# The u of a delta rule and the turn of attention heads, computed in four column groups of TensorE's array

## The chip, the core and the metric

The kernel runs on one core of a Trainium2 chip. TensorE (PE) multiplies matrices on an array of 128 x 128: a weight load (PEld) puts the stationary operand into it, and a matmul streams the moving operand through it into PSUM. VectorE (DVE), ScalarE (ACT) and GpSimd (POOL) compute on tiles of 128 partitions; SyncE (SP) issues transfers. Each engine runs its own instructions in order, and they wait for each other by semaphores that the kernel sets by hand. The metric is the time of one execution on the device in microseconds; lower is better.

## The reference

Two layers over 2 sequences of 2048 tokens of 128 features, each an attention part and a feed-forward part with a layer norm after it. The two places that matter here, cut:

```python
# first layer, second part: 8 heads of 64, queries and keys over all 2048 tokens
scores = einsum('bhid,bhjd->bhij', q * scale, k)
probs = softmax(scores, axis=-1)
attn = einsum('bhij,bhjd->bhid', probs, v)
out = einsum('bthe,bthk,ekd->btd', mask_o, attn, Wo)

# second layer, first part: delta rule in chunks of 32 tokens, 4 heads of 32
u = attn @ vc            # attn: inverse of a triangular 32 x 32 system per chunk and head
w = attn @ kbc
def step(S, x):          # over the chunks, one after another
    qi, ki, ui, wi = x
    a_loc = (qi @ ki.T) * incl_lower
    ui = ui - wi @ S
    oi = qi @ S + a_loc @ ui
    S = S + ki.T @ ui
```

## The kernel before

The program is a sequence of stages, each a function with its own tiles, semaphores and one instruction list per engine. The change touches two of them.

**attention_heads.** 16 heads (8 for each of 2 sequences), one after another; each has 4 blocks of 512 queries (QB), and each block 8 steps of 256 keys, so 32 steps a head, 512 in all. The heads between the first and the last of a sequence run in a loop whose body holds two. In a step TensorE computes a pair of tiles of maxima for a later block (`maximum`, L613, into ps_mp, which has one buffer), then the scores (L630, L631), and on every second step the products with the values for two earlier steps (`values`, L642, into ps_o, features in rows, queries in columns). VectorE reduces the maxima (L781), ScalarE takes the exponential (L730), VectorE and GpSimd each add up half of the exponentials (L796 and L888), and VectorE joins the two and folds them to 512 columns (L801, L806: `sums`). Four steps into the next block TensorE turns the finished block: `turn` waits for ScalarE's copy of ps_o (o_t) and for VectorE's sums, and for each of the 4 groups of 128 queries multiplies o_t by a matrix that adds its two halves (L651, `fold2`, 64 columns) and the sums by a column of ones (L652, one column), into the PSUM tile ps_x. The last matmul raises o_turned. VectorE then takes the reciprocals of the sums and multiplies (`normalise`, L811, L814), and GpSimd spreads the result over the five output gates (`mix`, L902) and adds it to the running sum over heads (L909; in a sequence's first head there is nothing to add to, and three of the four blocks have L902 alone). Between two turns, at fixed steps, the projections of the next head's queries and keys go through ps_x too (L595, L600); `x_free` waits for whoever read it last. After a turn comes the next step's `maximum`, which waits for VectorE's reduction of the pair before it (mp_free).

**delta_rule.** 16 tiles of 128 tokens; a tile has 4 chunks of 32, and each step of the recurrence is one chunk for both sequences and all 4 heads. GpSimd solves the triangular systems of later tiles, SyncE loads the solved blocks into `bd`, a block-diagonal matrix (4 chunks of 32 x 32) for each head and sequence. In the chunk loop TensorE forms the state's product (L1641), the outputs' first part (L1646) and the state's update (L1649); VectorE corrects ui (L1744) and masks the state (L1747). Between the third and the fourth chunk of a tile stands `values` for the next tile: for 2 sequences and 4 heads u (L1627, `bd` as weights, 128 columns, and 32 columns of b_tok streamed) and w (L1631, 32 columns of b_tok as weights, 128 columns of `bd` streamed, in the column group of the head: `tile_position=(0, h * MD)`). The fourth chunk's product with the state follows it on TensorE. ScalarE copies u and w for the next tile.

The tensors of these two places are 32-bit floats, and each of their matmuls appears in the trace as two weight loads and two matmuls.

Of the kernel before, what the change touches and what calls it, by code (L numbers as in the profile page):

```python
# [18 lines left out]
P = 128  # L19
# [8 lines left out]
H, DH, E, SEL = 8, 64, 5, 2  # L28
# [411 lines left out]
def attention_heads(nc, space, kept, lay, zo_dram, w_q, w_k):  # L440
# [15 lines left out]
    QT = QB // P  # L456
# [25 lines left out]
    sum_d, sum_p, sums = sb("sum_d", [P, 2, QB]), sb("sum_p", [P, 2, QB]), sb("sums", [P, QB])  # L482
    o_t = sb("o_t", [P, QB])
# [4 lines left out]
    fold2 = sb("fold2", [P, DH])  # L488
# [4 lines left out]
    turned_o = ps_x[:, 0:QT * (DH + 1)].rearrange("p (i k) -> p i k", i=QT)  # L493
# [48 lines left out]
    with space.block() as whole:  # L542
# [33 lines left out]
        def _(pe):  # L576
# [69 lines left out]
            def turn(head, qb):  # L646

                pe.wait_ge(o_copied, BEGUN + NQB * head.n + qb + 1)
                pe.wait_ge(d_added, BEGUN + DADDS * (NQB * head.n + qb + 1))
                for i in range(QT):  # L650
                    pe.matmul(turned_o[:, i, 0:DH], o_t[:, i * P:(i + 1) * P], fold2[:], start=True, stop=True)  # L651
                    last = pe.matmul(turned_o[:, i, DH:DH + 1], sums[:, i * P:(i + 1) * P], kept.ones[:, 0:1], start=True, stop=True)  # L652
                last.then_inc(o_turned, 1)

            def body(before, this, after):
# [398 lines left out]
MH, MD, CH = 4, 32, 32  # L1054
# [355 lines left out]
def delta_rule(nc, space, kept, lay, nt_dram, xt_dram):  # L1410
# [9 lines left out]
    NC = P // CH  # L1420
# [18 lines left out]
    bd = [sb(f"bd{s}", [P, BH, P]) for s in (0, 1)]  # L1439
    k_tok = [sb(f"k_tok{s}", [P, B, P]) for s in (0, 1)]  # L1440
    b_tok = sb("b_tok", [P, B, 2, P])
# [28 lines left out]
    def group_of(c):  # L1470
        return slice(c * CH, (c + 1) * CH)
# [18 lines left out]
    with space.block() as block:  # L1490
# [99 lines left out]
        def _(pe):  # L1590
# [29 lines left out]
            def values(i):  # L1620
                s = i % 2
                pe.wait_ge(bd_loaded[i % 2], BEGUN + 16 * NC * (i // 2 + 1))
                pe.wait_ge(t_copied, BEGUN + B * (i + 1))
                for b in range(B):
                    for h in range(MH):
                        cols = group_of(h)
                        pe.matmul(ps_t[b][:, U_AT, cols], bd[s][:, b * MH + h, :], b_tok[:, b, 1, cols], start=True, stop=True)  # L1627
                for b in range(B):
                    for h in range(MH):
                        cols = group_of(h)  # L1630
                        last = pe.matmul(ps_t[b][cols, W_AT, :], b_tok[:, b, 0, cols], bd[s][:, b * MH + h, :], start=True, stop=True,  # L1631
                                         tile_position=(0, h * MD))
                last.then_inc(uw_done, 1)
# [790 lines left out]
```

## Time and profile before

| | us |
|---|---|
| median of 3 runs | 3166.97 |
| lowest and highest run | 3162.84, 3171.18 |
| the profiled execution | 3172.62 |
| its span in the trace | 3170.9 |
| attention heads, first turn to last (265 to 1858) | 1593 |
| delta rule, first u to last product (2204 to 2520) | 316 |

The trace is that of one execution. A share of busy time is an average over stages with different limits; the rows further down are read stage by stage. A matmul's row gives its start and its whole length, and consecutive matmuls overlap, so the distance between starts is what one costs. The granted clock of TensorE has two levels here, 2.4 GHz (1.0) and 1.2 GHz (0.5); the clock of the other engines stays.

### The profile page before, as it was taken

What the parts mean: (1) busy time and instruction counts of PE and PEld (TensorE: products, weight loads), DVE (VectorE), ACT (ScalarE), POOL (GpSimd) and SP (SyncE); (2) the same over time, 40 slices, a digit from 0 to 9 for tenths busy, and PEclk for the clock granted to TensorE, in tenths of its full rate; (3) what the DMA queues carried; (4) which work ended last, traced back from release to release, by engine and by line L of the source; (5) the groups of instructions that cost most, each with busy time, mean ns of one, the idle gap of its engine ahead of it and who ended that gap; (6) DMA issues with size and microseconds to landing.
All of it is one profiled execution on the core that took longest, in us unless ns stands there. A gap on an engine that the chain in (4) does not pass through costs nothing. (4 is left out here: it accounts for less than half of the span.)

```text
span 3170.9 us, 36532 instructions
## 1 busy us (share of the span) xinstructions
PE 2538.9 (80%) x10939; PEld 1398.2 (44%) x10939; DVE 2051.6 (65%) x2698; ACT 954.7 (30%) x1501; POOL 1465.3 (46%) x858
## 2 busy tenths in 40 slices
PE   6439999999999999999999966855999797854172
PEld 5214444444444444444444444323888643323072
DVE  3478887888879987878878823463222374875234
ACT  3214444344434443344334312221111001421052
POOL 1035778777777777777777531013800000000403
PEclk9859999999999999999999967986555598875596
DMA  1100000000000000000000021004100000000412
GB/s 55 29 7 1 1 1 2 1 1 1 1 1 17 17 1 1 1 1 1 2 1 0 9 83 40 0 0 90 28 20 21 5 0 8 0 0 0 123 47 70
DMA packets 105863, 54.40 MB, mean 17 GB/s; under 512 B 49457, under 2 KB 100335, under 8 KB 105711
## 3 DMA queue, kind: packets, MB, share of 16 engines
q1 hardware_dynamic: 103663, 48.26, 5.7%
q0 software_dynamic: 2048, 4.20, 0.4%
q8 instruction: 86, 1.41, 0.2%
q14 instruction: 66, 0.54, 0.1%
HBM read 27.12 MB, written 20.97 MB: 15 GB/s over the span
## 5 line engine op out<-in xcount | busy, mean ns | idle before, releaser
L781 DVE TENSOR_REDUCE attention_heads_m_parts<-attention_heads_ps_mp 128x2 f32<-128x1024 f32 x512 | 624.4, 1219 | 253.9 <-PE attention_heads_ps_mp L613 251.0
L730 ACT ACTIVATE attention_heads_probs<-attention_heads_ps_s 128x1024 f32<-128x1024 f32 x512 | 524.4, 1025 | 820.6 <-PE attention_heads_ps_s L631 815.0
L642 PE MATMUL attention_heads_ps_o<-attention_heads_probs,attention_heads_v 128*64 128x512 f32 x2048 | 509.0, 619 | 0.0
L630 PE MATMUL attention_heads_ps_s<-attention_heads_qhh,attention_heads_khl 128*128 128x512 f32 x1024 | 463.6, 453 | 0.5 <-ACT attention_heads_probs L730 0.5
L631 PE MATMUL attention_heads_ps_s<-attention_heads_qlm,attention_heads_kh 128*128 128x512 f32 x1024 | 411.2, 402 | 0.0
L888 POOL TENSOR_TENSOR attention_heads_sum_p<-attention_heads_sum_p,attention_heads_probs 128x1024 f32<-128x1024 f32 x128 | 355.7, 2779 | 13.0 <-ACT attention_heads_probs L730 1.0
L613 PE MATMUL attention_heads_ps_mp<-attention_heads_khl,attention_heads_qhh 64*128 64x512 f32 x512 | 259.9, 508 | 80.7 <-DVE attention_heads_m_parts L781 78.9
L902 POOL TENSOR_TENSOR attention_heads_pool_tmp<-attention_heads_o_n,keep_o 128x1280 f32<-128x1280 f32 x58 | 137.7, 2374 | 333.8 <-DVE attention_heads_o_n L814 333.8
L796 DVE TENSOR_TENSOR attention_heads_sum_d<-attention_heads_sum_d,attention_heads_probs 128x1024 f32<-128x1024 f32 x128 | 287.1, 2243 | 1.6
L613 PEld LDWEIGHTS attention_heads_ps_mp<-attention_heads_khl,attention_heads_qhh 64*128 64x128 f32 x512 | 95.5, 187 | 419.8 <-DVE attention_heads_m_parts L781 297.1
L630 PEld LDWEIGHTS attention_heads_ps_s<-attention_heads_qhh,attention_heads_khl 128*128 128x128 f32 x1024 | 194.1, 190 | 152.9 <-issue 101.0
L613 PE MATMUL attention_heads_ps_mp<-attention_heads_kh,attention_heads_qhh 64*128 64x512 f32 x512 | 259.7, 507 | 0.0
L642 PEld LDWEIGHTS attention_heads_ps_o<-attention_heads_probs,attention_heads_v 128*64 128x64 f32 x2048 | 127.0, 139 | 249.9 <-issue 248.4
L631 PEld LDWEIGHTS attention_heads_ps_s<-attention_heads_qlm,attention_heads_kh 128*128 128x128 f32 x1024 | 196.5, 192 | 24.1
L909 POOL TENSOR_TENSOR big<-big,attention_heads_pool_tmp 128x1280 f32<-128x1280 f32 x58 | 194.2, 3348 | 4.6
L888 POOL TENSOR_TENSOR attention_heads_sum_p<-attention_heads_probs 128x1024 f32<-128x1024 f32 x64 | 180.1, 2815 | 27.3 <-ACT attention_heads_probs L730 27.3
L875 POOL TENSOR_TENSOR attention_heads_v<-attention_heads_v,attention_heads_pool_tmp 128x1024 f32<-128x1024 f32 x64 | 187.9, 2936 | 5.0
L801 DVE TENSOR_TENSOR attention_heads_sum_d<-attention_heads_sum_d,attention_heads_sum_p 128x1024 f32<-128x1024 f32 x64 | 151.1, 2361 | 41.8 <-POOL attention_heads_sum_p L888 40.9
L873 POOL TENSOR_TENSOR attention_heads_pool_tmp<-xv,gate_v 128x1024 f32<-128x1024 f32 x64 | 138.6, 2166 | 2.7 <-POOL attention_heads_v L873 2.2
L1167 POOL COPY big<-turned_inputs_x_n 128x256 f32 x32 | 13.4, 420 | 271.9 <-DVE turned_inputs_x_n L1121 271.9
L1744 DVE TENSOR_TENSOR delta_rule_ui<-delta_rule_ps_w,delta_rule_u 32x128 f32<-32x128 f32 x128 | 35.2, 286 | 145.2 <-PE delta_rule_ps_w L1641 138.4
L651 PE MATMUL attention_heads_ps_x<-attention_heads_fold,attention_heads_o_t 128*128 128x64 f32 x512 | 112.0, 303 | 14.4 <-DVE attention_heads_sums L806 8.2
(350 smaller groups left out, 3996.3 us busy)
## 6 DMA issues: line engine op xcount, KB each, us to landing
zo_dram<-big SPq DMA_DIRECT2D x8, 640.0 KB, 3.2
attention_output_zo_in<-zo_dram SPq DMA_DIRECT2D x16, 320.0 KB, 2.9
attention_heads_qlm<-attention_heads_m_rows SPq DMA_DIRECT2D x256, 0.5 KB
xs_dram<-route_tokens_zeros SPq DMA_DIRECT2D x1, 2560.0 KB
experts_x_in<-xs_dram SPq DMA_DIRECT2D x40, 64.0 KB, 1.8
ys_dram<-experts_y SPq DMA_DIRECT2D x40, 64.0 KB, 1.6
memory_attention_x_in<-L_attn_out_dram SPq DMA_DIRECT2D x16, 128.0 KB, 2.1
x_dram<-attention_inputs_x_n SPq DMA_DIRECT2D x16, 128.0 KB, 1.8
```

Of the source, the lines that this page charges most:

```text
L613: last = pe.matmul(ps_mp[:, c, :], qhh[rows, q * P:(q + 1) * P], high[rows, block(2 * half + c)], start=True, stop=True)
L630: pe.matmul(ps_s[:, t % 2, a, :], khl[head.s][:, keys], qhh[:, block(qb)], start=True, stop=False)
L631: last = pe.matmul(ps_s[:, t % 2, a, :], kh1[head.s][:, keys], qlm[:, block(qb)], start=False, stop=True)
L642: last = pe.matmul(ps_o[a * DH:(a + 1) * DH, :], v[head.s][:, 2 * j + a, :], probs[:, j, a, :], start=j == 0, stop=j == STEPS - 1)
L730: act.activation(probs[:, j], ps_s[:, t % 2], ACT.Exp).then_inc(exp_done, 1)
L781: dve.tensor_reduce(m_parts[:, q, 2 * half:2 * half + 2], ps_mp[:], AX.X, ALU.max).then_inc(mp_free, 1)
L796: dve.tensor_tensor(sum_d[:], probs[:, 0] if k == 0 else sum_d[:], probs[:, k + 1], ALU.add).then_inc(d_added, 1)
L801: dve.tensor_tensor(sum_d[:], sum_d[:], sum_p[:], ALU.add).then_inc(d_added, 1)
L873: ins = pool.tensor_tensor(v[head.s][:] if k == 0 else part, xv, gate, ALU.mult)
L875: ins = pool.tensor_tensor(v[head.s][:], v[head.s][:], part, ALU.add)
L888: pool.tensor_tensor(sum_p[:], probs[:, P_SLOT] if k == 0 else sum_p[:], probs[:, P_SLOT + 1 + k], ALU.add).then_inc(p_added, 1)
L909: pool.tensor_tensor(zo[:, tiles], zo[:, tiles], part, ALU.add).then_inc(z_added, 1)
```

## The change

In `turn`, each group of 128 queries is cut into four of 32. Each of the four takes 32 columns of o_t (or of the sums) as weights and its own column group of the array, and writes its own 32 rows of ps_x. All products with `fold2` come first, then all with the ones; 8 matmuls become 32, and the one semaphore stays on the last of them. In `values` of the delta rule, u is cut by chunk: the 128 columns of `bd` become four weights of 32 columns, each in the column group of its chunk; 8 matmuls become 32. w stays as it was. Over the program the turn's matmuls go from 512 to 2048 and those of u from 128 to 512.

```diff
@@ turn @@
                 for i in range(QT):
-                    pe.matmul(turned_o[:, i, 0:DH], o_t[:, i * P:(i + 1) * P], fold2[:], start=True, stop=True)
-                    last = pe.matmul(turned_o[:, i, DH:DH + 1], sums[:, i * P:(i + 1) * P], kept.ones[:, 0:1], start=True, stop=True)
+                    for g in range(P // 32):
+                        rows, queries = slice(g * 32, (g + 1) * 32), slice(i * P + g * 32, i * P + (g + 1) * 32)
+                        pe.matmul(turned_o[rows, i, 0:DH], o_t[:, queries], fold2[:], start=True, stop=True, tile_position=(0, g * 32))
+                for i in range(QT):
+                    for g in range(P // 32):
+                        rows, queries = slice(g * 32, (g + 1) * 32), slice(i * P + g * 32, i * P + (g + 1) * 32)
+                        last = pe.matmul(turned_o[rows, i, DH:DH + 1], sums[:, queries], kept.ones[:, 0:1], start=True, stop=True,
+                                         tile_position=(0, g * 32))
                 last.then_inc(o_turned, 1)
@@ values (delta rule) @@
                         cols = group_of(h)
-                        pe.matmul(ps_t[b][:, U_AT, cols], bd[s][:, b * MH + h, :], b_tok[:, b, 1, cols], start=True, stop=True)
+                        for c in range(NC):
+                            pe.matmul(ps_t[b][group_of(c), U_AT, cols], bd[s][:, b * MH + h, group_of(c)], b_tok[:, b, 1, cols],
+                                      start=True, stop=True, tile_position=(0, c * CH))
```

TensorE's order at a turn, between the scores of one step and the maximum of the next (out<-in, then rows x columns of the result; a minus is the kernel before, a plus the one after):

```order
 L631 MATMUL attention_heads_ps_s<-attention_heads_qlm,attention_heads_kh 128x512
-L651 MATMUL attention_heads_ps_x<-attention_heads_fold,attention_heads_o_t 128x64
-L652 MATMUL attention_heads_ps_x<-ones,attention_heads_sums 128x1
-L651 MATMUL attention_heads_ps_x<-attention_heads_fold,attention_heads_o_t 128x64
-L652 MATMUL attention_heads_ps_x<-ones,attention_heads_sums 128x1
-L651 MATMUL attention_heads_ps_x<-attention_heads_fold,attention_heads_o_t 128x64
-L652 MATMUL attention_heads_ps_x<-ones,attention_heads_sums 128x1
-L651 MATMUL attention_heads_ps_x<-attention_heads_fold,attention_heads_o_t 128x64
-L652 MATMUL attention_heads_ps_x<-ones,attention_heads_sums 128x1
+L653 MATMUL attention_heads_ps_x<-attention_heads_fold,attention_heads_o_t 32x64 x16
+L657 MATMUL attention_heads_ps_x<-ones,attention_heads_sums 32x1 x16
```

The eight matmuls that alternated are 16 for the outputs and then 16 for the sums; what stands around them stays.

TensorE's order between the third and the fourth chunk of a tile of the delta rule, before:

```order
L1649 MATMUL delta_rule_ps_s<-delta_rule_ui,delta_rule_k_tok 128x128 x2
L1627 MATMUL delta_rule_ps_t<-delta_rule_b_tok,delta_rule_bd 128x32 x8
L1631 MATMUL delta_rule_ps_t<-delta_rule_bd,delta_rule_b_tok 32x128 x8
L1641 MATMUL delta_rule_ps_w<-delta_rule_state,delta_rule_w 32x128 x2
L1646 MATMUL delta_rule_ps_o<-qk_nkb_vb,delta_rule_state 128x32 x2
```

and in the kernel after, where lines are eight further down:

```order
L1657 MATMUL delta_rule_ps_s<-delta_rule_ui,delta_rule_k_tok 128x128 x2
L1634 MATMUL delta_rule_ps_t<-delta_rule_b_tok,delta_rule_bd 32x32 x32
L1639 MATMUL delta_rule_ps_t<-delta_rule_bd,delta_rule_b_tok 32x128 x8
L1649 MATMUL delta_rule_ps_w<-delta_rule_state,delta_rule_w 32x128 x2
L1654 MATMUL delta_rule_ps_o<-qk_nkb_vb,delta_rule_state 128x32 x2
```

Only the 8 matmuls of u are replaced, by 32 at the same place.

## Rows read from the trace of the kernel before

**Rows 1.** The page: span, busy time by engine, granted TensorE clock in 40 slices.
```profile
span 3170.9 us, 36532 instructions
...
PE 2538.9 (80%) x10939; PEld 1398.2 (44%) x10939; DVE 2051.6 (65%) x2698; ACT 954.7 (30%) x1501; POOL 1465.3 (46%) x858
...
PEclk9859999999999999999999967986555598875596
```

**Rows 2.** Windows, attention and delta: us, PE, PEld, DVE, ACT, POOL busy, PEclk, DMA, GB/s.
```profile
265.00:1858.00 1593.00, 1506.37 (x6225) 730.99 (x6224) 1296.63 (x1170) 638.87 (x763) 1193.83 (x441) 0.97 0.01 4
2204.00:2520.00 316.00, 311.84 (x1867) 251.79 (x1866) 90.26 (x286) 35.26 (x140) 85.53 (x167) 0.52 0.09 21
```

**Rows 3.** Line L651: weight loads (ns min/median/max), then idle (us, times) by releaser.
```profile
L651 PEld LDWEIGHTS attention_heads_ps_x<-attention_heads_fold,attention_heads_o_t x512: 186/192/338, 265.1 to 1860.2; 128*128 128x128 f32 x171
...
  DVE attention_heads_sums L806: 21.0, 23
...
  DVE attention_heads_khl L770: 7.3, 14
```

**Rows 4.** Timeline 997 to 1024: start us, us, engine, line, out<-in, count, [idle before].
```profile
997.37 1.73 DVE L806 TENSOR_TENSOR attention_heads_sums<-attention_heads_sum_d 128x512 f32<-128x512 f32 x1
...
999.02 1.21 DVE L781 TENSOR_REDUCE attention_heads_m_parts<-attention_heads_ps_mp 128x2 f32<-128x1024 f32 x1
...
999.24 0.41 PE L651 MATMUL attention_heads_ps_x<-attention_heads_fold,attention_heads_o_t 128*128 128x64 f32 x2
...
1000.61 1.18 DVE L796 TENSOR_TENSOR attention_heads_sum_d<-attention_heads_probs 128x1024 f32<-128x1024 f32 x1
...
1001.09 0.18 PEld L613 LDWEIGHTS attention_heads_ps_mp<-attention_heads_khl,attention_heads_qhh 64*128 64x128 f32 x1
...
1001.71 1.22 DVE L781 TENSOR_REDUCE attention_heads_m_parts<-attention_heads_ps_mp 128x2 f32<-128x1024 f32 x1
...
1003.05 0.42 DVE L814 TENSOR_TENSOR attention_heads_o_n<-attention_heads_ps_x,attention_heads_r_sum 128x256 f32<-128x256 f32 x1
...
1003.55 2.35 POOL L902 TENSOR_TENSOR attention_heads_pool_tmp<-attention_heads_o_n,keep_o 128x1280 f32<-128x1280 f32 x1 [5.00 <-DVE attention_heads_o_n L814]
...
1005.06 1.23 DVE L781 TENSOR_REDUCE attention_heads_m_parts<-attention_heads_ps_mp 128x2 f32<-128x1024 f32 x1 [1.59 <-PE attention_heads_ps_mp L613]
...
1005.97 2.92 POOL L909 TENSOR_TENSOR big<-big,attention_heads_pool_tmp 128x1280 f32<-128x1280 f32 x1
...
1006.20 3.77 DVE L796 TENSOR_TENSOR attention_heads_sum_d<-attention_heads_sum_d,attention_heads_probs 128x1024 f32<-128x1024 f32 x1
...
1011.17 0.50 PE L613 MATMUL attention_heads_ps_mp<-attention_heads_khl,attention_heads_qhh 64*128 64x512 f32 x1 [0.75 <-DVE attention_heads_m_parts L781]
...
1023.91 0.29 PE L651 MATMUL attention_heads_ps_x<-attention_heads_fold,attention_heads_o_t 128*128 128x64 f32 x1
```

**Rows 5.** Line L651 on PE in windows 264:341, 873:976, 1173:1281 (8 records a turn).
```profile
L651 PE MATMUL attention_heads_ps_x<-attention_heads_fold,attention_heads_o_t x32: 217/275/303, 265.3 to 339.6; 128*128 128x64 f32 x32
...
L651 PE MATMUL attention_heads_ps_x<-attention_heads_fold,attention_heads_o_t x40: 275/288/324, 873.8 to 975.9; 128*128 128x64 f32 x40
...
L651 PE MATMUL attention_heads_ps_x<-attention_heads_fold,attention_heads_o_t x40: 217/302/473, 1173.6 to 1280.6; 128*128 128x64 f32 x40
```

**Rows 6.** Timeline of the delta stage, 2336 to 2347, one tile's values.
```profile
2337.60 0.72 DVE L1747 TENSOR_TENSOR delta_rule_state<-delta_rule_ps_s,delta_rule_heads 128x128 f32<-128x128 f32 x2 [0.72 <-PE delta_rule_ps_s L1649]
...
2337.92 3.49 PEld L1627 LDWEIGHTS delta_rule_ps_t<-delta_rule_b_tok,delta_rule_bd 128*128 128x128 f32 x16 [0.22 <-issue]
...
2341.47 0.63 PEld L1631 LDWEIGHTS delta_rule_ps_t<-delta_rule_bd,delta_rule_b_tok 128*32 128x32 f32 x16
...
2342.13 0.82 PEld L1641 LDWEIGHTS delta_rule_ps_w<-delta_rule_state,delta_rule_w 128*32 128x32 f32 x4
```

**Rows 7.** Timeline 2341.46 to 2341.67, PE: what starts in 0.2 us.
```profile
2341.47 0.44 PE L1631 MATMUL delta_rule_ps_t<-delta_rule_bd,delta_rule_b_tok 128*32 128x128 f32 x4
```

**Rows 8.** Line L1627: weight loads, first and last start.
```profile
L1627 PEld LDWEIGHTS delta_rule_ps_t<-delta_rule_b_tok,delta_rule_bd x256: 186/333/333, 2204.0 to 2499.9; 128*128 128x128 f32 x128
```

## The prediction

> **What bounds the kernel now.** I read the page first: TensorE is busy for 80% of 3170.9 us, and the line of its granted clock stands at nine tenths or more through the attention heads (about 265 to 1858 us) and at five in the delta stage (2204 to 2520) [rows 1]. The windows give the two stages that the change touches: 1593 us at a mean clock of 0.97, with TensorE busy for 1506, VectorE for 1297 and GpSimd for 1194; and 316 us at 0.52, TensorE busy for 312 and VectorE for 90 [rows 2]. So the delta stage is TensorE's alone, at the lower of its two levels, 1.2 GHz. In the attention TensorE and VectorE are both nearly full, and one of them alone can't set the pace.
>
> Next I read who waits at the turn. Of 64 turns 23 start when VectorE has the sums, and 14 waits end with its low half of K [rows 3]; the rest start behind the scores without such a wait. The timeline of one period shows why VectorE is late. From the sums (997.37) it works on with no gap through the maximum at 999.02, the add, the maximum at 1001.71 and the normalising at 1003.05, ending at 1003.47; GpSimd then multiplies (1003.55 to 1005.90) and adds (1005.97 to 1008.89); VectorE's next add starts at 1006.20 and takes 3.77 us where the one at 1000.61 took 1.18; and TensorE waits 0.75 us at 1011.17 for the maximum behind it [rows 4]. 1008.89 + 1.08 = 1009.97 is just where the long add ends: the two engines' passes over SBUF exclude each other. This chain needs TensorE hardly at all, and it closes the period of 24.67 us, from 999.24 to 1023.91 [rows 4].
>
> **Delta rule: the price of u.** Before, 8 matmuls of 128 weight columns and 32 streamed columns make 16 weight loads, in 3.49 us [rows 6]: (3.49 - 0.33) / 15 = 0.21 us each, with 0.333 us as the length of one load [rows 8]. The streaming of 32 columns is hidden behind the next load. From the first load of u to that of the state's product it is 2342.13 - 2337.92 = 4.21 us, of which w takes 0.66 [rows 6].
>
> After, 32 matmuls make 64 loads of 32 columns, in fours, one per column group. That fours overlap is shown by w, which already runs so: four matmuls start within 0.02 us, and none after them in the 0.2 us shown [rows 7]; w's 16 loads reach the next line in 0.66 us, three steps of 0.22 [rows 6]. There a step is the streaming of 128 columns. With 32 columns a step is at least a quarter, 0.053 us, of load and of streaming alike; if the two go on at once, 16 steps are 0.85 us, if one follows the other 1.71. I take 0.95, near the lower end, since in w the loads of 32 columns hide wholly behind the streaming. With 0.1 for the change of form and w's 0.66 the stretch is 1.7 us (bounds 1.6 and 2.5) and the gain 2.5 (1.7 to 2.6).
>
> All of it is on the path: the state that the next product waits for is ready at 2337.60 + 0.72 = 2338.32, 0.4 us after u begins [rows 6], still ahead of the shorter end. The 16 stretches lie between 2204.0 and 2499.9 [rows 8]. The first runs at the upper level, where I give it half, 1.2 us; 15 x 2.5 + 1.2 = **39 us** (27 to 40). What the engines behind it then wait for: ScalarE copies u and w one chunk earlier; GpSimd, which solves the systems that u needs, is busy for 86 of the 316 us [rows 2], and I cost its part at nothing; a tile that came too late would show as a wait ahead of u.
>
> **Attention: the price of a turn.** Now 16 loads of 128 columns take 1001.09 - 999.24 = 1.85 us, 0.107 each at 2.4 GHz and 0.14 at the end for the change to the next form [rows 4]. After, 16 steps of four: eight stream 64 columns (0.053 each, half of 0.107, by the same two cycles a column), eight stream one column behind a load of 32 (0.027 each, if nothing else holds them): 0.43 + 0.21 + 0.14 = 0.78. The array changes form on the way in too, at about 0.1, as it does now on the way out. So some 0.9 us, 0.95 less on TensorE. If load and streaming don't overlap, 0.21 more, 1.1 us.
>
> What of the 0.95 gets to the end is another matter. The next maximum's matmul waits for VectorE's reduction of 999.02, done at 1000.23 [rows 4], so TensorE gains 0.8 at most there; and VectorE, free at 1003.47, would start its maximum 0.8 earlier and then run into GpSimd's add, which stands where it stood, since it follows the normalising. The add ends at 1009.97 either way.
> - In the opening head of each sequence GpSimd only multiplies. There no turn waits, and four turns take (339.6 - 265.3 - 1.3) / 3 = 24.3 us each, against (975.9 - 873.8 - 1.3) / 4 = 25.2 in a middle head [rows 5]; 1.3 us is the spread of a turn's own records. Eight turns at 0.9: 7 us. The last head, with no head behind it to prepare for, has four more: 4 us.
> - The other 52 turns: if the chain of VectorE and GpSimd is closed, nothing; if all periods could come down from 25.2 to the 24.67 of the shown one, 52 x 0.5 = 26. I take 0.1 each, 5 us, because the shown period has that chain without a gap.
> - The low clock. Five turns with a stretch of it take 1280.6 - 1173.6 = 107.0 us against 102.1 without [rows 5]: 4.9 for one stretch. There TensorE is what the others wait for, and a turn costs it twice as much, so the whole saving, 1.9, counts. With a mean of 0.97 [rows 2] some 6% of 1593 us, 96 us, run at half, worth at most 48. I take a fifth, 9 us; from -20 (more of it, as TensorE idles more) to +25.
>
> Together **25 us** (0 to 45). Nothing else moves: no wait is added, the one increment stays on the last matmul, and the turn's order (all outputs, then all sums) delays neither, as VectorE waits for both.
>
> **The rule that speaks against it.** Rows 7 show four starts within 0.02 us, and rows 6 show 16 in 0.66 us and a rest; nothing in the rows shows a fifth start sooner. The Trainium skill, in TensorEngine Tiling (Array Packing), Instruction Overhead, says that each matmul has an overhead of some 60 cycles and that a dimension that is already small should not give the tiling factor; TensorE: Matmul & The Clock Gate, in the section on 56 against 53.3 ns, puts the least distance of two starts at about 25 ns, however few columns. By that, 64 starts are 1.6 us in either place: the delta stage would still gain some 29 us and the turn next to nothing. Four starts within 0.02 us disagree with it inside a four; between fours it is open.
>
> **The rivals.**
> - A floor for each matmul, the mechanism of that rule. What rows 6 show, 16 in four steps of 0.21, is 0.053 us a matmul, and it could be the price of a start and not of the streaming. Then u's 64 cost 3.41 us as before, the turn's 64 at twice the clock 1.71 + 0.24, 0.1 more than now; the time is 3167 to 3173. For it: no row shows a higher rate. Against it: four start at once and the next wait for the streaming. 0.10.
> - TensorE sets the attention everywhere, and 0.9 of each turn gets through: 64 x 0.9 + 39 = 97, 3070. For it: TensorE is busy for 95% of the stage. Against it: the 37 waits of rows 3, and the chain of rows 4. 0.10.
> - Slower. TensorE, with less to do between VectorE's releases, is granted the low level more often. Each further stretch costs 4.9 [rows 5]; against 39 + 11 of the surer gains it decides from the eleventh further stretch on, and with one more in each of the 16 heads it is 16 x 4.9 - 50 = +28, 3195. For it: the level did fall in stretches of the attention, in a stage where TensorE waits for VectorE. Against it: the same columns are streamed in less time, so a turn is denser than now. 0.05.
>
> **How the numbers follow.** The forecast, 0.75: 39 + 25 = 64 us off. The profiled execution took 3172.62 us, 1.7 more than its span; it would take 3108.6. The median of the runs is 3166.97, 5.7 less than this execution, so the forecast is 3103. The bounds of the two terms (27 to 40, 0 to 45) give 3082 to 3140, and the range is taken down to 3068 to hold the case of 0.10 at 3070. Left out are the floor and the slower case, 0.15, and a little of the forecast's ends. About 0.3%, 9.5 us, is what a measurement of this kernel can tell from no change. Faster by more: 0.75 + 0.10 = 0.85. Same: the floor, 0.10. Slower: 0.05.
>
> **What would show it.** u: the time from its first load to the state's product, 1.7 us where it was 4.21; 3.5 or more speaks for the floor, 2.5 for loads that don't hide. The turn: 0.9 us to the next maximum's matmul; 1.6 or more for the floor. The attention: turns of a middle head still 25 us apart, with more of TensorE's waits put down to VectorE's maximum, and opening heads nearer to 23.4; if middle heads fall to 24.3, TensorE did set the pace. The windows' mean clock there: 0.97 or more; under 0.95 the slower rival is at work. The prediction is wrong in its core if u doesn't fall below 2.5 us.

## The result, and the profile after

The changed kernel takes 3020.28 us (median of 4 runs, 3013.32 to 3034.06) against 3169.07 for the kernel before on the same chip: a ratio of 0.953, 95% interval 0.9481 to 0.958. The forecast was 3103, the range 3068 to 3140: faster, as forecast, but by more than twice as much, and outside the range. The profiled execution took 3014.26 us.

The page of after, the lines of [rows 1]:

```profile
span 3012.6 us, 44212 instructions
...
PE 2342.0 (78%) x14779; PEld 1214.6 (40%) x14779; DVE 2037.4 (68%) x2698; ACT 953.8 (32%) x1501; POOL 1466.3 (49%) x858
...
PEclk9859999999999999999999997797778798965596
```

The line of the granted clock is the news. The four slices of the delta stage stood at 5 before; now its slices stand at 7 and 8. The two stages in windows, as in [rows 2], the delta stage from its first u to its last state update:

```profile
265.00:1827.00 1562.00, 1444.30 (x9266) 660.10 (x9269) 1286.87 (x1170) 638.85 (x763) 1195.57 (x441) 0.98 0.01 4
2163.00:2361.00 198.00, 184.57 (x2618) 146.63 (x2618) 84.37 (x284) 33.62 (x139) 85.55 (x167) 0.84 0.15 34
```

The attention went from 1595 us (first turn to last) to 1562, the delta stage from 313 us (same bounds) to 198, at a clock of 0.84 in place of 0.52. With 8 us between the two stages and 2 behind them that is 33 + 115 + 8 + 2 = 158, the whole difference of the spans. The attention did about what was forecast; the delta stage gained three times the 39 us forecast for it.

One tile of the delta stage shows the two parts of that gain. In windows, a tile of before, and then two of after, one almost wholly at the lower level and one at the upper (each from the start of u to the next u):

```profile
2297.57:2317.74 20.17, 20.17 (x119) 16.32 (x118) 5.74 (x18) 2.27 (x9) 4.33 (x12) 0.50 0.14 40
```
```profile
2337.32:2348.04 10.72, 9.93 (x167) 8.02 (x166) 5.26 (x19) 2.17 (x9) 0.00 (x0) 1.00 0.01 2
2232.25:2249.53 17.28, 17.28 (x168) 13.52 (x167) 5.85 (x19) 2.27 (x9) 15.24 (x27) 0.51 0.09 18
```

At the lower level a tile lost 20.17 - 17.28 = 2.9 us; u has 2.7 of it, as the next rows show, where the forecast had 2.5 (the later tile's first 0.45 us also still ran at the upper level). The other 17.28 - 10.72 = 6.6 us is the clock, and all but 0.6 of it lies on lines that the change doesn't touch. u itself, in the timeline of weight loads, at the upper level and at the lower, to be held against [rows 6]:

```profile
2183.26 0.64 PEld L1634 LDWEIGHTS delta_rule_ps_t<-delta_rule_b_tok,delta_rule_bd 128*32 128x32 f32 x63
...
2183.81 0.39 PEld L1639 LDWEIGHTS delta_rule_ps_t<-delta_rule_bd,delta_rule_b_tok 128*32 128x32 f32 x15
2184.20 0.44 PEld L1649 LDWEIGHTS delta_rule_ps_w<-delta_rule_state,delta_rule_w 128*32 128x32 f32 x4
...
2249.53 0.95 PEld L1634 LDWEIGHTS delta_rule_ps_t<-delta_rule_b_tok,delta_rule_bd 128*32 128x32 f32 x64 [0.22 <-issue]
2250.35 0.66 PEld L1639 LDWEIGHTS delta_rule_ps_t<-delta_rule_bd,delta_rule_b_tok 128*32 128x32 f32 x16
2251.05 0.82 PEld L1649 LDWEIGHTS delta_rule_ps_w<-delta_rule_state,delta_rule_w 128*32 128x32 f32 x4
```

From u (L1634) to the state's product (L1649) it is 1.52 us at the lower level, where it was 4.21, and 0.94 at the upper. 64 loads take 0.82 us at the lower level, 0.013 each: the floor of 0.053 for each matmul, the prediction's first rival, is not there.

The turn, in the timeline of weight loads in an opening head, takes from 287.19 to 288.05, 0.86 us (0.9 was forecast).

```profile
287.19 0.49 PEld L653 LDWEIGHTS attention_heads_ps_x<-attention_heads_fold,attention_heads_o_t 128*32 128x32 f32 x32 [0.36 <-issue]
287.61 0.42 PEld L657 LDWEIGHTS attention_heads_ps_x<-ones,attention_heads_sums 128*32 128x32 f32 x32
288.05 0.18 PEld L613 LDWEIGHTS attention_heads_ps_mp<-attention_heads_khl,attention_heads_qhh 64*128 64x128 f32 x1
```

TensorE's waits in the attention (us in total, times, longest), after and then before:

```profile
PE attention_heads_ps_mp L613 <- DVE attention_heads_m_parts L787: 84.9, 148, 2.3
...
PE attention_heads_ps_x L653 <- DVE attention_heads_khl L776: 14.1, 22, 0.8
PE attention_heads_ps_x L653 <- DVE attention_heads_sums L812: 8.8, 2, 7.3
```
```profile
PE attention_heads_ps_mp L613 <- DVE attention_heads_m_parts L781: 62.7, 119, 1.7
PE attention_heads_ps_x L651 <- DVE attention_heads_sums L806: 8.2, 2, 7.2
...
PE attention_heads_ps_x L651 <- DVE attention_heads_khl L770: 5.6, 11, 0.8
```

The three waits for VectorE went from 76.5 to 107.8 us. So besides the 33 us by which the attention is shorter, 31 us of TensorE's time turned into waiting for VectorE, most of it ahead of the maximum, as forecast.

### The profile page after: what moved, and what is told of

It reads as the page before. It is cut to its first block and busy times, and to the rows that moved or that the text cites. A ratio compares the mean times of both kernels' runs of the same rounds, so it can differ in the third digit from the quotient of the medians.

```text
span 3012.6 us, 44212 instructions
## 1 busy us (share of the span) xinstructions
PE 2342.0 (78%) x14779; PEld 1214.6 (40%) x14779; DVE 2037.4 (68%) x2698; ACT 953.8 (32%) x1501; POOL 1466.3 (49%) x858
## 3 DMA queue, kind: packets, MB, share of 16 engines
q0 software_dynamic: 2048, 4.20, 0.5%
## 5 line engine op out<-in xcount | busy, mean ns | idle before, releaser
L802 DVE TENSOR_TENSOR attention_heads_sum_d<-attention_heads_sum_d,attention_heads_probs 128x1024 f32<-128x1024 f32 x128 | 266.9, 2085 | 1.6
L807 DVE TENSOR_TENSOR attention_heads_sum_d<-attention_heads_sum_d,attention_heads_sum_p 128x1024 f32<-128x1024 f32 x64 | 160.6, 2510 | 74.0 <-POOL attention_heads_sum_p L894 73.5
L915 POOL TENSOR_TENSOR big<-big,attention_heads_pool_tmp 128x1280 f32<-128x1280 f32 x58 | 208.3, 3591 | 4.6
L894 POOL TENSOR_TENSOR attention_heads_sum_p<-attention_heads_probs 128x1024 f32<-128x1024 f32 x64 | 167.9, 2623 | 27.9 <-ACT attention_heads_probs L736 27.9
L1361 PE MATMUL multi_scale_ps_y<-v_ch,multi_scale_taps 128*128 x240 | 107.4, 605 | 11.9 <-DVE multi_scale_taps L1392 9.0
L1409 DVE SCALAR_TENSOR_TENSOR multi_scale_far<-v_ch,multi_scale_w,multi_scale_far 128x512 f32<-128x512 f32 x120 | 90.2, 752 | 17.1
```

Source lines behind the costliest of these rows:

```text
L802: dve.tensor_tensor(sum_d[:], probs[:, 0] if k == 0 else sum_d[:], probs[:, k + 1], ALU.add).then_inc(d_added, 1)
L807: dve.tensor_tensor(sum_d[:], sum_d[:], sum_p[:], ALU.add).then_inc(d_added, 1)
L894: pool.tensor_tensor(sum_p[:], probs[:, P_SLOT] if k == 0 else sum_p[:], probs[:, P_SLOT + 1 + k], ALU.add).then_inc(p_added, 1)
L915: pool.tensor_tensor(zo[:, tiles], zo[:, tiles], part, ALU.add).then_inc(z_added, 1)
```

## The experiments

Theory A: u before was 16 loads of 128 columns with 32 streamed behind each, and this sparse stretch in each tile kept TensorE's clock at its lower level through the stage; the new u is dense, and the level comes up. Against it: the turn did it (B), the work and waits taken away did it (C), or the column groups as such (F). "Stage" below is the delta stage from the first u to the start of the last state update, in one profiled execution each. The ratio is to the kernel before as timed beside that run, so it, and not the medians, serves to set one run against another. Three of the profiles hold the same delta stage as after (after itself, u alone, turn twice); theirs took 198, 195 and 208 us at 0.84, 0.85 and 0.78, which shows how far the same stage can differ from one execution to another.

| run | median us | ratio to before, 95% | stage us | clock there |
|---|---|---|---|---|
| u alone | 3046.02 | 0.9645 (0.9573 to 0.9717) | 195 | 0.85 |
| turn alone | 3139.19 | 0.9924 (0.9882 to 0.9965) | 310 | 0.53 |
| after + sparse | 3151.55 | 0.997 (0.9933 to 1.0007) | 324 | 0.55 |
| after + dense | 3063.21 | 0.9676 (0.9629 to 0.9724) | 237 | 0.84 |
| old u, dense between | 3211.35 | 1.0132 (1.0064 to 1.0199) | 354 | 0.56 |
| u in two groups | 3094.18 | 0.9799 (0.9759 to 0.9838) | 276 | 0.58 |
| before, masking later | 3160.17 | 0.9964 (0.992 to 1.0007) | 307 | 0.53 |
| old u, 128 streamed | 3072.0 | 0.9673 (0.962 to 0.9725) | 222 | 0.86 |
| old u, a quarter | 3118.36 | 0.9841 (0.9766 to 0.9916) | 267 | 0.56 |
| turn twice | 3055.52 | 0.9651 (0.9614 to 0.9688) | 208 | 0.78 |
| outputs in groups | 2993.98 | 0.947 (0.9437 to 0.9503) | 181 | 0.83 |
| wait filled | 3011.94 | 0.9509 (0.9455 to 0.9563) | 184 | 0.92 |
| masking later | 2999.08 | 0.9464 (0.9411 to 0.9516) | 179 | 0.89 |
| outputs in groups, masking later | 2983.1 | 0.94 (0.9345 to 0.9455) | 160 | 0.89 |

**Each part alone.** The first run takes `turn` as it was, the second u as it was (the two halves of the diff).

> The delta rule's u in column groups alone; the turn as before. Theory A (the clock): without the sparse matmuls of u TensorE keeps the upper level for most of the delta stage, so the stage itself falls from 311 us (first u to last state product) to about 196 us, and nothing changes in the attention: about 3169 - 117 = 3052 us. Theory B (the turn brought it: it ends the stages ahead in another state of the clock, and the delta stage profits): u alone brings the 39 us forecast, 3130 us, and the stage's granted clock stays near 0.52.

> The turn in column groups alone; u as before. Theory A: the attention gains the 31 us that the trace of after shows between the first and the last turn, and the delta stage stays at 311 us and a granted clock of 0.52: about 3169 - 31 = 3138 us. Theory B: 3169 - 31 - 78 = 3060 us, with the delta stage at a clock near 0.84.

Windows of the attention and of the delta stage, u alone, then the turn alone:

```profile
284.00:1868.00 1584.00, 1496.42 (x6240) 725.00 (x6240) 1289.51 (x1172) 638.33 (x763) 1193.98 (x441) 0.98 0.01 4
2204.00:2400.00 196.00, 183.18 (x2626) 145.25 (x2628) 84.65 (x286) 33.60 (x139) 86.29 (x168) 0.85 0.15 35
```
```profile
267.00:1828.00 1561.00, 1441.79 (x9311) 660.93 (x9309) 1299.23 (x1172) 638.87 (x763) 1196.63 (x441) 0.98 0.01 4
2163.00:2474.00 311.00, 307.97 (x1861) 248.40 (x1863) 90.15 (x286) 34.77 (x139) 85.25 (x166) 0.53 0.10 22
```

Theory A has both (3052 and 3138 expected), B neither. u brings 112 us of the 149 ((1 - 0.9645) x 3162), the turn 24 (its interval lies below 1), and 0.9645 x 0.9924 = 0.957 lies within the interval of the whole.

**Sparse work put back, and dense work in its place.** Between u and w of the changed kernel, into PSUM columns that nobody reads:

```diff
+                for b in range(B):
+                    for h in range(MH):
+                        pe.matmul(ps_w[b][:, 1, group_of(h)], bd[s][:, b * MH + h, :], b_tok[:, b, 1, group_of(h)], start=True, stop=True)
```
```diff
+                for b in range(B):
+                    for j in range(2):
+                        pe.matmul(ps_w[b][:, 1:3, :].rearrange("p a c -> p (a c)"), kept.ident[:], k[:, b, 0:2 * P], start=True, stop=True)
```

> The changed kernel, and behind the new u the 8 old matmuls of u once more (128 weight columns, 32 streamed columns, 16 records), written to PSUM columns that nobody reads; the result is unchanged. Theory A: the sparse stretch brings the lower level back, so all of the delta stage runs at half: 311 us plus the new u's 0.9 us in each of 16 tiles, 325 us, against 196; about 3020 + 129 = 3149 us, mean granted clock of the stage under 0.6. Theory C (the gain is the work taken away and the waits on it, and the clock only a by-product): the added work costs its own time, 1.75 us a tile at the upper level or 3.5 at the lower, 28 to 56 us: 3048 to 3076 us.

> The changed kernel, and at the same place as in the run with the sparse matmuls 4 matmuls of 128 weight columns and 256 streamed columns (8 records of 0.21 us at the upper level, 1.71 us a tile), written to PSUM columns that nobody reads; the result is unchanged. About the same time on TensorE as the sparse ones, but dense. Theory A: the clock does not fall, and may stay up where the changed kernel still lost it: 16 x 1.71 = 27 us at most, less up to 33 us that the stage's remaining low stretches cost: 3015 to 3050 us, granted clock of the stage 0.84 or more. Theory C: the same as the sparse run, 3048 to 3076 us.

Windows of the stage, sparse, then dense, and after the first the added loads in one tile:

```profile
2174.00:2500.00 326.00, 319.44 (x2889) 259.77 (x2891) 89.90 (x286) 34.86 (x139) 86.39 (x168) 0.55 0.09 21
...
2396.05 3.49 PEld L1638 LDWEIGHTS delta_rule_ps_w<-delta_rule_b_tok,delta_rule_bd 128*128 128x128 f32 x16
```
```profile
2186.00:2424.00 238.00, 225.42 (x2759) 176.03 (x2762) 83.87 (x286) 33.31 (x139) 84.40 (x165) 0.84 0.12 28
```

At the upper level the two additions were worked out to cost about the same time (1.75 and 1.71 us); the kernels lie 88 us apart. The sparse one adds 126 us to the stage, 56 of them its own (16 x 3.49), and the rest is the level. The dense one leaves the level at 0.84; it cost 39 us, more than the 27 that theory A allowed at most, as its tiles still fell to the lower level, about once each, and its 3063 lies in the span that C gave. The pair speaks for A; its second half alone does not.

**The wait or the sparse u?** Is it VectorE's masking, behind which TensorE waits in a tile's third chunk? The kernel before, with

```diff
-                    if c == 1 and i + 1 < NI:
+                    if c == 2 and i + 1 < NI:
                         expand(i + 1)
```

> The kernel before (old u, old turn) with VectorE's masking after the third chunk. Theory A (the sparse old u by itself keeps the stage at the lower level): there TensorE has nearly no wait in the third chunk (1.6 us in the whole stage), so nothing is gained: 3157 to 3169 us, granted clock of the stage 0.50 to 0.55. Theory H (the waits alone bring the level down, and the old u could live at the upper level): stage 16 x (10.7 + 1.2 - 0.55) = 182 us against 313, about 3035 us.

```profile
2206.00:2514.00 308.00, 306.45 (x1861) 247.78 (x1863) 90.93 (x286) 34.77 (x139) 84.66 (x165) 0.53 0.10 22
```

No: with the old u the stage stays at 0.53, whichever chunk the masking follows.

**Half remedies.** The kernel before with dense matmuls between those of u, and the changed kernel with u in two groups:

```diff
                         pe.matmul(ps_t[b][:, U_AT, cols], bd[s][:, b * MH + h, :], b_tok[:, b, 1, cols], start=True, stop=True)
+                        pe.matmul(ps_w[b][:, 1, :], kept.ident[:], k[:, b, 0:P], start=True, stop=True)
```
```diff
-                        for c in range(NC):
-                            pe.matmul(ps_t[b][group_of(c), U_AT, cols], bd[s][:, b * MH + h, group_of(c)], b_tok[:, b, 1, cols],
-                                      start=True, stop=True, tile_position=(0, c * CH))
+                        for c in range(2):
+                            half = slice(c * 64, (c + 1) * 64)
+                            pe.matmul(ps_t[b][half, U_AT, cols], bd[s][:, b * MH + h, half], b_tok[:, b, 1, cols],
+                                      start=True, stop=True, tile_position=(0, c * 64))
```

> The kernel before (u and turn as before), and behind each of u's 8 matmuls one matmul of 128 weight columns and 128 streamed columns into PSUM columns that nobody reads (16 more records of 0.107 us at the upper level in each of 16 tiles); the result is unchanged. Theory A (the clock follows how densely TensorE streams, not the shape of u as such): the delta stage then runs mostly at the upper level although u costs more than before; at the 0.84 of the run with added dense work a tile is about (10.7 + 2.9) / 0.84 = 16.2 us, the stage 16 x 16.2 - 6 = 253 us against 311: about 3162 - 58 = 3104 us. Theory F (it is the column groups themselves that free the clock): the stage stays at 0.52, and 16 x 3.4 us of dense work comes on top: 3162 + 55 = 3217 us.

> The changed kernel with u in two column groups of 64 columns in place of four of 32 (16 matmuls, 32 records, half of their streaming wasted as before on zeros). By the loads (64 columns, two at a time) u is 16 steps of at least 0.053 us at the upper level, 0.85 us, where four groups take 0.55 and the old form 1.75. If the clock does as with four groups: 196 + 15 x 0.35 = 201 us for the stage, about 3026 us. If the half as dense u lets the clock fall for good: 311 less 16 x 1.8 at the lower level, 282 us for the stage, about 3107 us. I take the first with 0.7.

Windows of the stage, dense between, then two groups:

```profile
2203.00:2558.00 355.00, 349.51 (x2109) 290.45 (x2107) 88.86 (x285) 34.75 (x139) 86.22 (x168) 0.56 0.08 19
```
```profile
2164.00:2441.00 277.00, 268.32 (x2116) 212.53 (x2118) 89.46 (x286) 34.77 (x139) 84.81 (x165) 0.58 0.11 24
```

Both missed: theory A expected 3104 and gave 0.7 to 3026. In both, u's stretch is denser than before, and the level stays down. In the first every second load still has only 32 columns behind it. So F was open again: perhaps the level comes only with four column groups, or with a short u.

**Streaming, length, or the groups?** Two kernels on the old form settle that. The first streams 128 columns behind each of the same 16 loads; the second issues only 2 of the 8 matmuls.

```diff
-                        pe.matmul(ps_t[b][:, U_AT, cols], bd[s][:, b * MH + h, :], b_tok[:, b, 1, cols], start=True, stop=True)
+                        pe.matmul(ps_t[b][:, U_AT, :], bd[s][:, b * MH + h, :], b_tok[:, b, 1, :], start=True, stop=True)
```
```diff
+                        if h > 0:
+                            continue
                         pe.matmul(ps_t[b][:, U_AT, cols], bd[s][:, b * MH + h, :], b_tok[:, b, 1, cols], start=True, stop=True)
```

> The kernel before, with u's 8 matmuls in the old form (no column groups) but streaming 128 columns behind each load of 128 instead of 32. It changes the computation: each of the 8 writes the whole of u over the one before, so u and all that follows it is not the reference's. Same loads, same number of records, more work. Theory A' (what keeps the level low is that u is 16 loads with almost nothing streamed): the stage goes to the upper level though u is not shorter; as with the added dense work 0.84 or more, stage 198 + 16 x 1.2 / 0.84 = 221 us against 311, about 3163 - 90 = 3073 us. Theory F (the column groups free the level, or only a shorter u does): stage at 0.52 as before, 3163 us or a little over.

> The kernel before with only 2 of u's 8 matmuls in each tile, in the old form (4 records, 0.43 us at the upper level where the change has 0.55). It changes the computation: three of four heads get no u of their own. Theory A' (a short enough sparse stretch leaves the level up, column groups or not): the stage about as in the changed kernel, 194 to 215 us, 3163 - 110 = 3053 us. Theory F (the column groups themselves): the lower level stays, 311 - 15 x 2.6 = 272 us, 3124 us.

Windows, first of the stage with 128 streamed, and of one of its tiles from u to the state's product and from there to the next tile; then of the stage with a quarter of u, and u's loads in one tile of it:

```profile
2198.00:2421.00 223.00, 209.97 (x1851) 173.52 (x1850) 83.28 (x284) 33.30 (x139) 86.03 (x168) 0.86 0.13 30
...
2250.92:2254.86 3.94, 3.94 (x33) 3.68 (x33) 0.40 (x2) 0.00 (x0) 3.47 (x7) 0.57 0.01 4
2254.86:2264.65 9.79, 9.00 (x99) 7.09 (x87) 4.86 (x17) 2.17 (x9) 8.00 (x22) 1.00 0.15 28
```
```profile
2189.00:2457.00 268.00, 261.43 (x1672) 203.79 (x1674) 89.68 (x286) 34.74 (x139) 85.80 (x167) 0.56 0.11 25
...
2266.42 0.93 PEld L1629 LDWEIGHTS delta_rule_ps_t<-delta_rule_b_tok,delta_rule_bd 128*128 128x128 f32 x4
2267.41 0.63 PEld L1633 LDWEIGHTS delta_rule_ps_t<-delta_rule_bd,delta_rule_b_tok 128*32 128x32 f32 x16
```

This is the clearest pair. With the same loads, four times the columns and no column group, the stage gains 91 us. (3073 us was expected and 3072 measured; that they meet so closely is in part luck, as the kernel before took 3173 beside this run and not the 3163 of the sum.) The two rows of a tile say how: u and w still pass mostly at the lower level, 0.57, and behind them the level comes back, while in the tile of before above it stays at 0.50 to the end. With a u hardly longer than the new one (0.99 us to w against 0.82) but sparse, it stays at 0.56, where theory A in its new form had expected 3053; 3118 is near F's 3124. Yet F falls with the first run: the groups aren't needed, nor is a shorter u. The second run also limits A. With three quarters of the sparse loads gone the level stays down, so the runs don't show that these loads alone held it there, and no run has a tile without any u. What they do show: with the new u, or with 128 columns behind each of the old loads, the level comes up, and with the sparse loads put back beside the new u it goes down again.

**What the turn is worth.** The changed kernel with the turn issued twice in a row:

> The changed kernel with the turn of outputs and sums issued twice in a row (the second writes the same values again); the result is unchanged. The second turn costs TensorE about 0.6 us. Theory D (in the middle heads VectorE and GpSimd close the period, and TensorE has time left): only the 8 turns of the opening heads, the last 4 and the stretches at the lower level pay, 12 x 0.6 + 11 x 0.6 = 14 us at most: 3025 to 3034 us, middle heads still about 25 us a turn. Theory E (TensorE sets the pace in all heads): 64 x 0.6 = 38 us, 3058 us, middle heads 25.6 us a turn.

The two turns of an opening head, from their first weight load to the next line:

```profile
299.46 0.49 PEld L653 LDWEIGHTS attention_heads_ps_x<-attention_heads_fold,attention_heads_o_t 128*32 128x32 f32 x32 [0.37 <-issue]
...
301.03 0.18 PEld L613 LDWEIGHTS attention_heads_ps_mp<-attention_heads_khl,attention_heads_qhh 64*128 64x128 f32 x1
```

3055.5, near theory E's 3058, but not by its route. The second turn costs 0.71 us (1.57 to the next line in place of 0.86), so E would be 64 x 0.71 = 45 us in the attention, and the attention grew by 24 (1562 to 1586). 10 us came from the delta stage (208 us at 0.78), which first fell to the lower level in its second tile, and in after in its fourth; the second turn changes nothing there, so this part is chance as far as is known. Turns of the middle heads without a stretch at the lower level went from 24.98 us on the mean to 25.21. About a third of the second turn's time gets through there: VectorE and GpSimd close that period mostly, not wholly.

**A version that beats both.** The level still falls six times in the stage of after. The two falls that last longest within it, 20.5 us each, come half a microsecond behind u's start, at 2232.7 and 2297.6. TensorE's timeline ahead of the first of them shows two waits for VectorE, the longer one while VectorE masks the next tile's products:

```profile
2229.87 0.63 PE L1649 MATMUL delta_rule_ps_w<-delta_rule_state,delta_rule_w 128*32 128x128 f32 x4 [0.16 <-DVE delta_rule_state L1755]
2230.43 0.63 PE L1654 MATMUL delta_rule_ps_o<-qk_nkb_vb,delta_rule_state 128*128 128x32 f32 x4
2231.61 0.71 PE L1657 MATMUL delta_rule_ps_s<-delta_rule_ui,delta_rule_k_tok 32*128 32x128 f32 x4 [0.55 <-DVE delta_rule_ui L1752]
```

The same two waits, as long, stand ahead of the u at 2348.04, behind which the level holds for another 7 us; so they are not enough for a fall by themselves. L1654, between them, is the other line that streams 32 columns behind loads of 128. Four kernels work on these places: L1654 in four column groups, the wait filled with a matmul, the masking issued a chunk later (the edit shown above), and the first and third together.

```diff
-                    pe.matmul(ps_o[:, 0, b, rows], state[:, b, :], q[:, b, chunk_of(i, c)], start=c == 0 and b == 0, stop=False)
+                    for g in range(NC):
+                        pe.matmul(ps_o[group_of(g), 0, b, rows], state[:, b, group_of(g)], q[:, b, chunk_of(i, c)],
+                                  start=c == 0 and b == 0, stop=False, tile_position=(0, g * CH))
```
```diff
+                if c == 2:
+                    pe.matmul(ps_s[0][:, 1:3, :].rearrange("p a c -> p (a c)"), kept.ident[:], k[:, 0, 0:2 * P], start=True, stop=True)
```

> The changed kernel, and the same turn into column groups for the one other line of the delta stage that streams 32 columns behind loads of 128: the outputs from the state, 2 matmuls (4 records, 0.52 us at the upper level) a chunk become 8 (16 records in four steps of four, about 0.15 us). They stand between the product of the state with w and VectorE's addition; VectorE's first addition is done some 0.35 us before the state update starts now, except in the third chunk of a tile, where TensorE waits. Theory A: 48 chunks x 0.3 us = 14 us at the upper level, and what is left of the lower level (about 33 us) goes in part, since another sparse stretch is gone: 2975 to 3008 us, about 2990. If TensorE, waiting more, is granted the lower level more often: slower than the changed kernel, 3030 to 3050 us.

> The changed kernel, and one matmul of 128 weight columns and 256 streamed columns (2 records, 0.43 us at the upper level) in the third chunk of each tile, ahead of the wait for VectorE's addition, where TensorE waits 0.55 us at the upper level; it writes PSUM columns that nobody reads, and the result is unchanged. Theory G (the level falls behind the two waits of the third chunk, together with u's short weight loads): the wait is filled with streaming, the level stays up, the stage goes from 198 to about 16 x 10.7 + 3 = 174 us: about 2997 us. If the fall has another cause: nothing at the upper level, up to 0.4 us a tile at the lower: 3020 to 3030 us.

> The changed kernel with VectorE's masking of the next tile's attention products (1.28 us, two additions of a tile wait behind it) issued after the third chunk instead of after the second. Its end then falls beside u and w of the next tile, where TensorE does not wait for VectorE; the 0.55 us of waiting in the third chunk goes. Theory G: with the wait the falls of the level go too: 15 x 0.55 = 8 us and the 25 us of low stretches, stage 198 - 33 = 165 us, 2987 us, granted clock of the stage 0.95 or more. If the falls do not come from this wait: 8 to 10 us alone, 3011 us, granted clock 0.84.

> The changed kernel with both: the state's outputs in four column groups, and VectorE's masking after the third chunk. With the outputs in groups a tile at the upper level took 9.8 us, of which about 0.9 is the wait in the third chunk. Theory G: 16 x 8.9 + 4 = 147 us for the stage against 181, 2994 - 34 = 2960 us. If the level falls as often as it did: 2994 - 15 x 0.9 / 0.83 = 2978 us. Either way faster than the changed kernel (3020).

Windows of the stage, in this order:

```profile
2165.00:2347.00 182.00, 159.91 (x3392) 131.41 (x3394) 84.93 (x285) 33.61 (x139) 84.82 (x165) 0.83 0.16 37
```
```profile
2176.00:2361.00 185.00, 179.76 (x2653) 139.60 (x2651) 83.70 (x285) 33.41 (x139) 85.44 (x166) 0.92 0.16 37
```
```profile
2166.00:2346.00 180.00, 173.75 (x2630) 139.00 (x2631) 84.45 (x286) 33.53 (x139) 86.20 (x168) 0.89 0.17 38
```
```profile
2177.00:2337.00 160.00, 147.09 (x3387) 121.26 (x3386) 84.05 (x284) 33.50 (x139) 84.85 (x165) 0.89 0.18 42
...
2248.00:2337.00 89.00, 83.37 (x2057) 68.64 (x2053) 52.33 (x181) 20.60 (x86) 23.64 (x44) 1.00 0.16 33
```

The outputs in groups took the median to 2994, as expected (2990), though at the same level, 0.83, in a stage of 181 us. Filling the wait, or taking it away, gave stages of 184 and 179 us at 0.92 and 0.89, 14 and 19 us less than after's where theory G expected 24 and 33. These stages lie below, and their levels above, the three profiles with after's delta stage, so the wait seems to be one cause of the falls and is not the only one; one profile each does not show it surely. The times don't separate any of the three kernels from the changed one: their ratios, 0.947, 0.9509 and 0.9464, have intervals that overlap with its 0.9481 to 0.958. (Against its expectation the filling matmul changes the result: it writes, with a start flag, into the PSUM tile in which the state's sum runs, and that kernel's state is not the reference's. It is read for the level alone.) Outputs in groups and masking later together give 2983 us, 0.94 of before with an interval below that of the changed kernel. That is nearer to the 2978 expected if the level goes on falling than to G's 2960, and it does fall: the second half of the stage, in the last row, runs at the upper level throughout, at 9.0 us a tile where before had 20.2, but ahead of it stand three tiles of 13 to 16 us.

## Why the prediction missed

- **The delta stage, 39 us forecast, 115 measured.** The step that failed is the sum 15 x 2.5 + 1.2: it takes the lower level of all but the first tile as a property of the stage, which the change leaves as it is. u's shortening at that level was sized well (2.69 us a tile against 2.5; 1.52 to the product, just below the bound of 1.6). What was put at nothing is that the level itself moves when u is streamed more densely. By [rows 2] TensorE is busy for 312 of 316 us at 0.52, and that looks like an engine at its limit, but 16 of its loads in each tile had only 32 columns streamed behind them. By u alone 15 x 2.69 + 1.2 is some 42 us; the rest of the 115, some 73, is the level, above all on the other lines of the stage, which now run at the upper one for much of the time. The same change of level was priced for the attention, as a risk; in the delta stage it was the larger term, and a gain.
- **That all of u's gain is on the path** held: the tile at the lower level lost 2.9 us. GpSimd's part at nothing held too: the one wait of u for a transfer into `bd` is 0.8 us, once.
- **The turn** took 0.86 us where 0.9 was forecast. Its parts lay otherwise: the outputs took 0.42 as worked out, the sums 0.30 and not 0.21 (the second turn's run shows them without the change of form). The term that was too small is the 0.027 for a step of four that streams one column; it took 0.30 / 8 = 0.038.
- **The attention, 25 us forecast,** was 33 in the two profiled executions and 24 by the turn alone. Over the profiles of this study the attention took 1574 to 1595 us with the old turn (six, mean 1583) and 1559 to 1564 with the new (nine, mean 1561), 22 us; the profile of before, at 1595, is the longest of the six. Opening heads came from 24.3 to 23.5 us a turn (23.4 forecast). Turns of middle heads without a stretch at the lower level lost 0.3 and not 0.1, and all turns of middle heads together 0.4, so some 8 of the 33 us went with that level (9 forecast). One reading of a row was wrong: the 37 waits that [rows 3] count take TensorE and its weight loads apart. Turn by turn, they fall on 30 of the 64 turns, and on 40 after; by the list of TensorE's own waits above it is 13 and 24. The conclusion, that the middle heads don't wait for TensorE alone, rested on the chain of [rows 4] as well and stood.
- **The rivals.** The floor for each matmul is out, and with it the rule behind it, as the prediction applied it to one start after another: the Trainium skill, TensorEngine Tiling (Array Packing), Instruction Overhead, has some 60 cycles for each matmul, and here 64 loads with their matmuls pass in 0.82 us at the lower level, 12.8 ns each. A floor for each column group is not ruled out: a step of four matmuls, one for each group, takes 0.051 us at the lower level and 0.033 at the upper, and 0.038 in the sums, which stream one column. TensorE setting the attention everywhere (3070) is refuted by the second turn: half of its 45 us came through. The slower case did not come: the clock of the attention is 0.98.
- **The range** held the right side and was too narrow: no case in it had the level of the delta stage change.

Open: why dense matmuls between those of the old u, and u in two groups, did not bring the level up although they stream more; whether a tile without u would stay down; and what lets the level fall in after, the wait in the third chunk aside. No run took these apart.

## What to carry to other kernels

A stage whose clock stands at the lower level while TensorE is busy all the time need not be at its limit: look for lines that stream few columns behind wide weight loads, and price the whole stage at the upper level as a case of its own. Such a line can cost twice, by its own loads and by the clock of everything around it; here the second was the larger. Making it somewhat denser may not do: two of the runs here stayed at the lower level. A cheap trial is to let the same loads stream more: if more work makes the stage faster, the clock was the bound.

## What was not expected of the hardware

- Work added to TensorE shortened a stage: 128 columns streamed in place of 32 behind the same loads took it from 313 us to 222, and the granted clock from 0.52 to 0.86 (with a u that is not the reference's).
- The busy share of the profile doesn't tell the level apart: TensorE is busy for 99% of the delta stage before, at 0.52, and for 93% after, at 0.84.
- Column-group matmuls of 32 columns pass at 12.8 ns each at the lower level (0.82 us for 64), about what streaming gives (a quarter of the 0.21 us of a step of 128 columns, for four matmuls, is 13 ns each), but at 8.3 ns at the upper (2183.26 to 2183.79 for 64): a factor of 1.5 where the clock has 2. So something other than streaming seems to hold them there; the sums of a turn, with one column, pass at 9.4 ns (0.30 us for 32). What it is, no run shows.
